# Weights arrive transposed, in one transfer a head: scaled and cast on ScalarE, subtracted on GpSimd

## Chip, core and metric

One core of a Trainium2 chip runs the kernel. The time is device microseconds (us) of one execution; of several runs the median counts. Engines: TensorE (PE), VectorE (DVE), ScalarE (ACT), GpSimd (POOL), and the SP queue, which starts the DMA transfers.

## What is computed

A transformer block in fp32: layer norm, causal attention with 16 heads of 128 columns and a residual, then layer norm, eight summed 256x256 factors, a bias and a residual. x is 2048 rows of 256.

```python
def _L0_attn_ref(x, W_K, W_Q, W_V, W_O):
    k = jnp.einsum('ihd,bpd->biph', W_K, x)
    q = jnp.einsum('ihd,bpd->biph', W_Q, x)
    v = jnp.einsum('ihd,bpd->biph', W_V, x)
    scores = jnp.einsum('biph,biqh->biqp', k, q)
    mask = jnp.tril(jnp.ones((pos, pos), dtype=x.dtype))
    masked = scores * mask - jnp.float32(10000000000.0) * (1.0 - mask)
    attn = jax.nn.softmax(masked / jnp.sqrt(jnp.float32(d_head)), axis=-1)
    z = jnp.einsum('biqp,biph->biqh', attn, v)
    ...
    out = jnp.einsum('df,bqf->bqd', W_O, z_flat)
x = x + _L0_attn_ref(_layernorm(x, axis=-1), W_K, W_Q, W_V, W_O)
x = x + _L0_ffn_ref(_layernorm(x, axis=-1), factors, bias)
```

## The kernel before

Every fp32 product is made of three fp16 products: an operand a is split into a_hi (its fp16 cast) and a_lo (what the cast left), and hi x hi, lo x hi and hi x lo are summed in PSUM. So each operand has a `_hi` that ScalarE writes and a `_lo` that another engine gets by subtraction.

Attention goes head by head, and a head has 16 slots, one for each tile of 128 query rows, in the order `ORDER`: 9, 6, 8, 7, 15, 0, 14, 1, 13, 2, 12, 3, 10, 5, 11, 4. Tile t has (t + 1) x 128 columns of keys. In slot k TensorE makes the scores of tile k (lines 601 to 607), one *piece* of the next head's preparation, the values of the tile six slots back (549 to 551) and the output of the one seven back (619 to 621). VectorE takes the row maximum (942, 944) and the bias of the exponential (950). ScalarE, one slot late, casts the probabilities to p_hi (731) and takes the exponential (741). GpSimd subtracts to p_lo (429). SP transposes p_hi and p_lo by DMA (384). Each engine has its own queue and runs it strictly in its written order; semaphores alone tie the queues together. Two heads, 32 slots, are one pass of a hardware loop, from slot 7 of one head to slot 6 of the one after next, with an unrolled piece ahead and behind.

The weights of the next head are worked into those slots, one piece each, through the one PSUM bank `m_ps`:

```python
    PIECES = [("max", 0), ("spread", 0), ("wqk", 0), ("k", 0), ("q", 0), ("k", 1), ("q", 1), ("wvo", 0)]
    for c in range(2, NC):
        PIECES += [("k", c), ("q", c)]
    PIECES += [("v", c) for c in range(NC)]
```

Slot 14 of the head before takes the largest absolute weight of each partition (`amax`, 797). Slot 0 (`max`) and slot 1 (`spread`) make of it a power of two for each matrix, `w_scale` (815 to 809, by way of the 4 columns `top_diag`, 817). Slot 2 (`wqk`) transposes the query and key weights on TensorE, 4 times 128x128 in fp32 (458); ScalarE scales and casts them out of PSUM to `w_hi` (661, 662) and VectorE subtracts to `w_lo` (830). Slots 3 to 6 make keys and queries of the first 1024 rows (466), slot 7 (`wvo`) does for the value and output weights what slot 2 did (664, 665, 830), slots 8 to 11 make the other keys and queries and 12 to 15 the values (475). The four weight matrices of a head come in four transfers of 128 KB (354, 355), which SP starts in slot 9, two heads ahead of their use.

Ahead of slot 0 of head 0 is a prologue: the rows of x are normalised (347) in four chunks of 512, transposed on TensorE (489), and head 0's pieces are made between them. Its reciprocal roots are polished on GpSimd (`newton`, 336 to 343), which then sums the factors (418).

Of the kernel before, what the change touches and what calls it, by code (L numbers as in the profile page):

```python
# [30 lines left out]
def preln_attention_ffn(nc, x, w_k, w_q, w_v, w_o, factors, bias, out):  # L31
    S, D = x.shape[1], x.shape[2]
    H, Dh = w_k.shape[0], w_k.shape[1]
# [32 lines left out]
    assert NP == QT  # L66
    WQK, WVO = (PIECES.index((w, 0)) for w in ("wqk", "wvo"))
# [52 lines left out]
    def pieces_before(it, k):  # L120

        if isinstance(it, int) and 2 * it + k // QT + 1 >= H:
            return NP * H
        return it * (2 * NP) + (NP * (k // QT + 1) + k % QT)

    def piece_of(it, k):

        return None if isinstance(it, int) and 2 * it + k // QT + 1 >= H else k % QT
# [5 lines left out]
    def hi_pieces_before(it, k):  # L134
        if isinstance(it, int) and 2 * it + k // QT + 1 >= H:
            return (NP - 2) * H
        return hi_pieces(it, k, k % QT - 1)
# [42 lines left out]
    with ExitStack() as ctx:  # L180
# [13 lines left out]
        w_raw = sb("w_raw", [P, 4, D], F32)  # L194
        w_hi = sb("w_hi", [P, 3, KD, P], F16)
# [58 lines left out]
        def head0_place(j):  # L254
# [5 lines left out]
            return NC if what == "wvo" else "mzom"[c] if what == "v" else "m"  # L260
# [5 lines left out]
        def head0_before(j):  # L266

            needs = WVO + 1 if PIECES[j][0] == "v" else WQK + 1 if PIECES[j][0] in "kq" else 0
            return max([needs] + [i + 1 for i in range(j) if head0_place(i) == head0_place(j)])
# [27 lines left out]
        scale_step = sem("scale_step")  # L297
        piece_full = sem("piece_full")
# [28 lines left out]
        wo_dram = w_o.rearrange("(k p) (i h) -> p k i h", p=P, h=Dh)  # L327
# [23 lines left out]
        def _(sp):  # L351
            def load_weights(head):
                for j, w in enumerate((w_q, w_k, w_v)):
                    sp.dma_start(w_raw[:, j, :], w[bass.ds(head, 1)].rearrange("i h d -> h (i d)")).then_inc(w_loaded, 16)
                sp.dma_start(w_raw[:, 3, :].rearrange("p (k h) -> p k h", k=KD),
                             wo_dram[:, :, bass.ds(head, 1), :].rearrange("p k i h -> p k (i h)")).then_inc(w_loaded, 16)
# [8 lines left out]
            sp.wait_ge(piece_full, WVO + 1)  # L365
            load_weights(1)

            def slot(it, k):
# [16 lines left out]
                if k % QT == WVO + 2 and k < SLOTS and not (isinstance(it, int) and 2 * it + k // QT + 2 >= H):  # L385
                    sp.wait_ge(piece_full, pieces(it, k, WVO))
# [9 lines left out]
        def _(pool):  # L396
# [13 lines left out]
            for c in range(NC):  # L410
                newton(nc.gpsimd, pool, c, c * TPC, (c + 1) * TPC, X_SCALE)


# [7 lines left out]
            def slot(it, k):  # L421
                if exists(it, k):
# [23 lines left out]
        def _(pe):  # L446
            mm = nc.tensor.matmul

            def piece(j, m_ps=m_ps[:, :]):
# [48 lines left out]
            def head0_piece(j):  # L498
                what, c = PIECES[j]
                if what in "kq":  # L500
                    pe.wait_ge(xt_hi_done, KD * (c + 1))
                    pe.wait_ge(xt_lo_done, KD * (c + 1))
                if head0_before(j):
# [8 lines left out]
            head0_piece(1)  # L512
            head0_piece(2)
            turn_x(0)
            head0_piece(3)
            turn_x(1)
            head0_piece(4)
            head0_piece(5)
            turn_x(2)
            head0_piece(6)  # L520
            head0_piece(7)
            head0_piece(8)
            turn_x(3)
            head0_piece(9)
            head0_piece(10)
            head0_piece(11)
# [83 lines left out]
            def output(it, k):  # L610

                ko = k - LAG_OUT
                if exists(it, ko):
                    pe.wait_ge(z_hi_ready, tiles(it, ko))
                    pe.wait_ge(z_lo_ready, tiles(it, ko))
                    if exists(it, ko - 1):
                        pe.wait_ge(acc_added, tiles(it, ko - 1))
                    zp, hp = par(ko), hpar(ko)
# [4 lines left out]
            def next_piece(it, k):  # L623
                j = piece_of(it, k)
                if j is not None:
                    pe.wait_ge(piece_hi_done, hi_pieces_before(it, k))
                    pe.wait_ge(piece_lo_done, pieces_before(it, k))
                    if j == 0:
                        pe.wait_ge(amax_ready, it * 2 + (k // QT + 2))
                    piece(j)  # L630
# [23 lines left out]
        def _(act):  # L654
            def piece_hi(j, hp, full, m_ps=m_ps):
# [4 lines left out]
                if what == "wqk":  # L660
                    nc.scalar.mul(w_hi[:, 0, :, :], m_ps[:, 0:D], w_scale[:, 0:1])
                    nc.scalar.mul(w_hi[:, 1, :, :], m_ps[:, D:2 * D], w_scale[:, 1:2]).then_inc(piece_hi_done, 1)
                elif what == "wvo":
                    nc.scalar.mul(w_hi[:, 2, :, :], m_ps[:, 0:D], w_scale[:, 2:3])
                    nc.scalar.mul(wo_hi[:, hp, :], m_ps[:, D:2 * D], w_scale[:, 3:4]).then_inc(piece_hi_done, 1)
                else:
                    if what == "v":
                        dst = v_hi[:, hp, c * TPC:(c + 1) * TPC, :]
                    else:
                        dst = (k_hi if what == "k" else q_hi)[:, hp, c * BANK:(c + 1) * BANK]  # L670
                    nc.scalar.mul(dst, m_ps[:, :], QKV_DOWN).then_inc(piece_hi_done, 1)  # L671
# [18 lines left out]
            head0_hi(0)  # L690
            head0_hi(1)
            first_std(1)
            head0_hi(2)
            xt_hi_part(0)
            first_std(2)
            head0_hi(3)
            xt_hi_part(1)
# [344 lines left out]
```

## Time and profile before

| | us |
|---|---|
| Median of three runs | 1202.77 |
| Lowest and highest run | 1197.71, 1203.87 |
| The profiled execution | 1203.9 |
| its span in the trace | 1202.0 |

The profile shows one execution: how long each engine was busy, what each waited for, and when each instruction ran. Times within it are microseconds from the start of its span, durations of single instructions nanoseconds where marked so. Idle time before an instruction stands in square brackets with the engine that ended it. The granted clock is the share of its full speed that TensorE was given.

### The profile page before, as it was taken

The page shows a single profiled execution, that of the slowest core. Times are in us where ns is not written, and L with a number is a line of the kernel's source. Part 1 is how long each engine was busy: PE and PEld are TensorE (multiplying, and loading weights), DVE is VectorE, ACT ScalarE, POOL GpSimd, SP SyncE. Part 2 cuts the span into 40 slices and gives each one's busy share as a digit, 9 for nine tenths or more (in the row PEclk, how much of TensorE's full clock was granted, in tenths as well). Part 3 has the DMA queues.
Part 4 walks back from the last instruction along what each step waited for, and adds up shares of the span by engine and source line. Part 5 has one row for each costly group of instructions (what it writes and reads, how often), then busy time and mean ns, then how long its engine had stood idle before and what let it go on. Part 6 is the DMA issues. An engine that isn't in the chain of part 4 may idle for free.

```text
span 1202.0 us, 33389 instructions
## 1 busy us (share of the span) xinstructions
PE 1141.3 (95%) x12104; PEld 850.6 (71%) x12104; DVE 940.8 (78%) x2568; ACT 746.8 (62%) x1068; POOL 599.7 (50%) x307
## 2 busy tenths in 40 slices
PE   6689999999999999999999999999999999999887
PEld 4357777686867768677776867677686777777675
DVE  6577878687777878678786887778786787877885
ACT  3375766576665666567665766666665675766752
POOL 1454545454554545445454545545454455556551
PEclk8899999999999999999999999999999999999998
DMA  5159888788886978779787887868777797878961
GB/s 162 40 102 156 131 146 144 128 140 138 142 136 130 138 143 135 127 137 139 140 144 123 140 138 142 140 131 137 141 139 125 134 143 138 145 129 138 154 131 50
DMA packets 591489, 159.71 MB, mean 133 GB/s; under 512 B 574816, under 2 KB 591328, under 8 KB 591328
## 3 DMA queue, kind: packets, MB, share of 16 engines
q1 hardware_dynamic: 591328, 157.49, 74.6%
q8 instruction: 110, 1.80, 0.6%
q14 instruction: 51, 0.42, 0.2%
HBM read 12.71 MB, written 2.10 MB: 12 GB/s over the span
## 4 chain that ended last, share of the span: by engine, by line
PE 89%; DVE 6%; ACT 3%; issue 2%; DMA 0%; SPq 0%; POOL 0%; ACTq 0%; DVEq 0%
PE m_ps L466 13%; PE z_ps L549 10%; PE s_ps L601 10%; PE z_ps L550 10%; PE z_ps L551 10%; PE s_ps L602 9%; PE s_ps L603 9%; PE m_ps L475 7%; PE o_ps L619 2%; PE o_ps L620 2%; PE o_ps L621 2%; ACT prob L741 2%; PE m_ps L458 1%; PE s_ps L607 1%; DVE prob L347 1%
## 5 line engine op out<-in xcount | busy, mean ns | idle before, releaser
L429 POOL TENSOR_TENSOR p_lo<-prob,p_hi 128x1280 f16<-128x1280 f32 (+15 forms) x256 | 574.5, 2254 | 547.7 <-ACT p_hi L731 547.7
L549 PE MATMUL z_ps<-pt_hi,v_hi 128*128 128x128 f16 x2176 | 394.3, 220 | 6.3 <-DVE z_lo L978 6.3
L550 PE MATMUL z_ps<-pt_lo,v_hi 128*128 128x128 f16 x2176 | 394.2, 220 | 0.0
L551 PE MATMUL z_ps<-pt_hi,v_lo 128*128 128x128 f16 x2176 | 394.1, 220 | 0.0
L741 ACT ACTIVATE prob<-s_ps,exp_bias,c_score 128x1280 f32<-128x1280 f32 (+15 forms) x256 | 323.3, 1263 | 44.6 <-DVE exp_bias L950 44.6
L731 ACT CAST p_hi<-prob 128x1280 f16<-128x1280 f32 (+15 forms) x256 | 279.7, 1093 | 1.3
L601 PE MATMUL s_ps<-k_hi,q_hi 128*128 128x512 f16 (+3 forms) x640 | 223.2, 349 | 18.9 <-issue 15.7
L549 PEld LDWEIGHTS z_ps<-pt_hi,v_hi 128*128 128x128 f16 x2176 | 215.8, 99 | 25.6 <-issue 9.6
L550 PEld LDWEIGHTS z_ps<-pt_lo,v_hi 128*128 128x128 f16 x2176 | 214.5, 99 | 15.5
L602 PE MATMUL s_ps<-k_lo,q_hi 128*128 128x512 f16 (+3 forms) x640 | 223.4, 349 | 0.0
L944 DVE TENSOR_REDUCE neg_max<-s_ps 128x1 f32<-128x640 f32 (+7 forms) x256 | 192.6, 752 | 38.3 <-issue 24.0
L603 PE MATMUL s_ps<-k_hi,q_lo 128*128 128x512 f16 (+3 forms) x640 | 220.8, 349 | 0.0
L551 PEld LDWEIGHTS z_ps<-pt_hi,v_lo 128*128 128x128 f16 x2176 | 214.6, 99 | 0.0
L942 DVE TENSOR_REDUCE neg_max_half<-s_ps 128x1 f32<-128x1024 f32 x128 | 156.1, 1220 | 20.8 <-PE s_ps L603 18.0
L959 DVE SCALAR_TENSOR_TENSOR acc<-o_ps,out_scale,acc 128x256 f32<-128x256 f32 x256 | 121.7, 475 | 10.7 <-PE o_ps L621 8.5
L601 PEld LDWEIGHTS s_ps<-k_hi,q_hi 128*128 128x128 f16 x640 | 62.9, 98 | 67.5 <-issue 17.3
L671 ACT ACTIVATE q_hi<-m_ps 128x512 f16<-128x512 f32 x60 | 35.8, 597 | 115.2 <-PE m_ps L466 115.2
L972 DVE TENSOR_SCALAR z_hi<-z_ps 128x128 f16<-128x128 f32 x256 | 72.5, 283 | 41.1 <-PE z_ps L551 39.3
L603 PEld LDWEIGHTS s_ps<-k_hi,q_lo 128*128 128x128 f16 x640 | 63.0, 98 | 58.3 <-issue 0.6
L671 ACT ACTIVATE v_hi<-m_ps 128x512 f16<-128x512 f32 x62 | 37.0, 597 | 99.4 <-PE m_ps L475 99.4
L671 ACT ACTIVATE k_hi<-m_ps 128x512 f16<-128x512 f32 x60 | 35.8, 597 | 100.0 <-PE m_ps L466 100.0
L602 PEld LDWEIGHTS s_ps<-k_lo,q_hi 128*128 128x128 f16 x640 | 62.8, 98 | 45.3 <-issue 0.3
(136 smaller groups left out, 1772.7 us busy)
## 6 DMA issues: line engine op xcount, KB each, us to landing
pt_hi<-p_hi SPq DMA_TRANSPOSE x256, 3.9
pt_lo<-p_lo SPq DMA_TRANSPOSE x256, 3.7
acc<-in_L_attn_x SPq DMA_DIRECT2D x4, 512.0 KB, 6.2
w_raw<-in_L_attn_W_Q SPq DMA_DIRECT2D x16, 128.0 KB, 3.0
w_raw<-in_L_attn_W_K SPq DMA_DIRECT2D x16, 128.0 KB, 2.4
w_raw<-in_L_attn_W_V SPq DMA_DIRECT2D x16, 128.0 KB, 2.4
w_raw<-in_L_attn_W_O SPq DMA_DIRECT2D x16, 128.0 KB, 3.1
f_raw<-in_L_ffn_factors SPq DMA_DIRECT2D x1, 2048.0 KB, 12.1
```

The costliest lines, as they stand in the source:

```text
L429: nc.gpsimd.tensor_tensor(out=p_lo[:, pp, cols], in0=prob[:, pp, cols], in1=p_hi[:, pp, cols], op=ALU.subtract).then_inc(p_lo_ready, 1)
L466: last = mm(m_ps[:, :], wt[:, m, kd, :], xt[:, kd, c * BANK:(c + 1) * BANK], start=(n == 0), stop=(n == 3 * KD - 1))
L549: mm(z_ps[:, 0:P], v_hi[:, hp, b, :], pt_hi[:, pt, b0 + b, :], start=(b == 0), stop=False)
L550: mm(z_ps[:, 0:P], v_hi[:, hp, b, :], pt_lo[:, pt, b0 + b, :], start=False, stop=False)
L551: last = mm(z_ps[:, 0:P], v_lo[:, hp, b, :], pt_hi[:, pt, b0 + b, :], start=False, stop=(b == n - 1))
L601: mm(s_ps[:, b0 + b, 0:w], q_hi[:, hp, tq], k_hi[:, hp, ks], start=True, stop=False)
L602: mm(s_ps[:, b0 + b, 0:w], q_hi[:, hp, tq], k_lo[:, hp, ks], start=False, stop=False)
L603: last = mm(s_ps[:, b0 + b, 0:w], q_lo[:, hp, tq], k_hi[:, hp, ks], start=False, stop=(b < nb - 1))
L731: nc.scalar.copy(p_hi[:, pp, cols], prob[:, pp, cols]).then_inc(p_hi_ready, 1)
L741: nc.scalar.activation(prob[:, p_place(k), columns(k)], s_ps[:, :, :].rearrange("p b n -> p (b n)")[:, b0 * BANK:b0 * BANK + w], ACT.Exp, ...
L942: v.tensor_reduce(neg_max_half[:, pp:pp + 1], s_flat[:, 0:split], AX.X, ALU.max, negate=True)
L944: v.tensor_reduce(neg_max[:, pp:pp + 1], s_flat[:, split:w], AX.X, ALU.max, negate=True).then_inc(max_done, 1)
```

## The change

The four weight matrices are laid out anew ahead of the launch: query, key and value transposed, and the output matrix sliced by head, all of one head side by side, so that one transfer of 512 KB brings a head's weights as TensorE wants them. The pieces `wqk` and `wvo` are gone from all engines. ScalarE scales the four matrices into a new fp32 buffer `w_s`, casts the first three to `w_hi` at once (slot 2) and the fourth to `wo_hi` in slot 8. GpSimd subtracts to `w_lo`, 768 columns, ahead of p_lo of slot 1, and to `wo_lo` ahead of p_lo of slot 7. Four new semaphores carry this. The key, query and value pieces keep slots 3 to 6 and move from 8 to 15 one slot up, to 7 to 14. Slots 2 and 15 have no piece.

```diff
-    PIECES = [("max", 0), ("spread", 0), ("wqk", 0), ("k", 0), ("q", 0), ("k", 1), ("q", 1), ("wvo", 0)]
-    for c in range(2, NC):
+    PIECES = [("max", 0), ("spread", 0)]
+    for c in range(NC):
         PIECES += [("k", c), ("q", c)]
     PIECES += [("v", c) for c in range(NC)]
...
+    WQKV_SLOT, WO_SLOT, LOAD_SLOT = 2, LAG_OUT + 1, LAG_OUT + 2
+    SLOT_PIECE = [0, 1, None] + list(range(2, NP))
+    SLOT_PIECE += [None] * (QT - len(SLOT_PIECE))
...
-                for j, w in enumerate((w_q, w_k, w_v)):
-                    sp.dma_start(w_raw[:, j, :], w[bass.ds(head, 1)].rearrange("i h d -> h (i d)")).then_inc(w_loaded, 16)
-                sp.dma_start(w_raw[:, 3, :].rearrange("p (k h) -> p k h", k=KD),
-                             wo_dram[:, :, bass.ds(head, 1), :].rearrange("p k i h -> p k (i h)")).then_inc(w_loaded, 16)
+                sp.dma_start(w_raw[:, :, :], weights[bass.ds(head, 1)].rearrange("i p j d -> p (i j) d")).then_inc(w_loaded, 16)
...
+            def qkv_lo(done):
+                pool.wait_ge(w_hi_done, done)
+                nc.gpsimd.tensor_tensor(out=w_lo[:, :, :, :].rearrange("p j k h -> p (j k h)"),
+                                        in0=w_s[:, 0:3, :].rearrange("p j d -> p (j d)"),
+                                        in1=w_hi[:, :, :, :].rearrange("p j k h -> p (j k h)"), op=ALU.subtract).then_inc(w_lo_done, 1)
+
+            def o_lo(hp, done):
+                pool.wait_ge(w_hi_done, done)
+                nc.gpsimd.tensor_tensor(out=wo_lo[:, hp, :], in0=w_s[:, 3, :], in1=wo_hi[:, hp, :],
+                                        op=ALU.subtract).then_inc(w_lo_done, 1)
...
+            first_newton(0)
+            first_newton(1)
+            qkv_lo(1)
+            first_newton(2)
+            first_newton(3)
+            o_lo(0, 2)
...
+                if k % QT == WQKV_SLOT - 1 and exists(it, k) and prepares(it, k):
+                    qkv_lo(it * 4 + (2 * (k // QT) + 3))
+                if k % QT == WO_SLOT - 1 and exists(it, k) and prepares(it, k):
+                    o_lo(1 - hpar(k), it * 4 + (2 * (k // QT) + 4))
...
-                elif what in ("wqk", "wvo"):
-                    for b in range(4):
-                        last = nc.tensor.transpose(m_ps[:, b * P:(b + 1) * P],
-                                                   w_raw[:, 2 * (what == "wvo") + b // 2, (b % 2) * P:(b % 2 + 1) * P],
-                                                   ident32[:, :])
...
+                    if j == 2:
+                        pe.wait_ge(w_hi_done, it * 4 + (2 * (k // QT) + 3))
+                        pe.wait_ge(w_lo_done, it * 4 + (2 * (k // QT) + 3))
                     piece(j)
...
+            def qkv_hi(count, before):
+
+                act.wait_ge(w_scale_ready, count)
+                if before is not None:
+                    act.wait_ge(w_lo_done, before)
+                for j in range(4):
+                    last = nc.scalar.mul(w_s[:, j, :], w_raw[:, j, :], w_scale[:, j:j + 1])
+                last.then_inc(w_scaled, 1)
+                act.wait_ge(w_scaled, count)
+                nc.scalar.copy(w_hi[:, :, :, :].rearrange("p j k h -> p (j k h)"),
+                               w_s[:, 0:3, :].rearrange("p j d -> p (j d)")).then_inc(w_hi_done, 1)
+
+            def o_hi(hp):
+
+                nc.scalar.copy(wo_hi[:, hp, :], w_s[:, 3, :]).then_inc(w_hi_done, 1)
...
                     piece_hi(j, 1 - hpar(k), pieces(it, k, j))
+                if k % QT == WQKV_SLOT and exists(it, k) and prepares(it, k):
+                    qkv_hi(it * 2 + (k // QT + 2), it * 4 + (2 * (k // QT) + 2))
+                if k % QT == WO_SLOT and exists(it, k) and prepares(it, k):
+                    act.wait_ge(out_full, tiles(it, k - WO_SLOT))
+                    o_hi(1 - hpar(k))
```

The order of instructions on two engines, at slots 1 to 3 of head 0, where head 1 is prepared; every later head has the same order there. Line numbers are those of each kernel. First ScalarE before, from the exponential of slot 1 (896 columns) to that of slot 2 (1152) and the first keys:

```order
L741 ACTIVATE prob,row_sum<-s_ps,exp_bias,c_score 128x896
L661 ACTIVATE w_hi<-m_ps,w_scale 128x256
L662 ACTIVATE w_hi<-m_ps,w_scale 128x256
L731 CAST p_hi<-prob 128x896
L741 ACTIVATE prob,row_sum<-s_ps,exp_bias,c_score 128x1152
L671 ACTIVATE k_hi<-m_ps 128x512
```

The two instructions between the exponential and p_hi read the transposed weights out of PSUM. ScalarE now, over the same stretch:

```order
L785 ACTIVATE prob,row_sum<-s_ps,exp_bias,c_score 128x896
L709 ACTIVATE w_s<-w_raw,w_scale 128x256 x4
L712 CAST w_hi<-w_s 128x768
L775 CAST p_hi<-prob 128x896
L785 ACTIVATE prob,row_sum<-s_ps,exp_bias,c_score 128x1152
L701 ACTIVATE k_hi<-m_ps 128x512
```

Five instructions stand there in place of two, all from SBUF to SBUF, and they come ahead of p_hi of slot 1. GpSimd before, the subtractions of slots 0 to 4:

```order
L429 TENSOR_TENSOR p_lo<-prob,p_hi 128x1280
L429 TENSOR_TENSOR p_lo<-prob,p_hi 128x896
L429 TENSOR_TENSOR p_lo<-prob,p_hi 128x1152
L429 TENSOR_TENSOR p_lo<-prob,p_hi 128x1024
L429 TENSOR_TENSOR p_lo<-prob,p_hi 128x2048
```

Now one more stands ahead of p_lo of slot 1:

```order
L464 TENSOR_TENSOR p_lo<-prob,p_hi 128x1280
L426 TENSOR_TENSOR w_lo<-w_s,w_hi 128x768
L464 TENSOR_TENSOR p_lo<-prob,p_hi 128x896
L464 TENSOR_TENSOR p_lo<-prob,p_hi 128x1152
L464 TENSOR_TENSOR p_lo<-prob,p_hi 128x1024
```

The subtraction of the weights has come to GpSimd, between the subtractions of slots 0 and 1.

## Rows read from the trace of the kernel before

**Rows 1.** The page's busy time of each engine, share, instructions:

```profile
PE 1141.3 (95%) x12104; PEld 850.6 (71%) x12104; DVE 940.8 (78%) x2568; ACT 746.8 (62%) x1068; POOL 599.7 (50%) x307
```

**Rows 2.** Whom TensorE waited for, 78 to 1057 us: total, times, longest:

```profile
PE s_ps L601 <- issue: 15.7, 6, 2.8
```

**Rows 3.** TensorE's timeline, two heads: start us, us, line, output<-inputs, count:

```profile
263.74 0.22 PE L607 MATMUL s_ps<-mask_b,ident_b 128*128 128x128 bf16 x1
...
266.51 0.61 PE L458 MATMUL m_ps<-ident,w_raw 128*128 128x128 f32 x4
266.95 0.22 PE L549 MATMUL z_ps<-pt_hi,v_hi 128*128 128x128 f16 x1
...
270.47 0.59 PE L466 MATMUL m_ps<-xt_hi,w_hi 128*128 128x512 f16 x2
...
1035.53 0.61 PE L458 MATMUL m_ps<-ident,w_raw 128*128 128x128 f32 x4
...
1039.50 0.59 PE L466 MATMUL m_ps<-xt_hi,w_hi 128*128 128x512 f16 x2
```

**Rows 4.** VectorE's timeline in slots 0 and 1 of the first of these heads:

```profile
262.23 0.62 DVE L817 TENSOR_SCALAR top_diag<-ident,top 128x4 f32<-128x4 f32 x1
...
264.00 1.09 DVE L944 TENSOR_REDUCE neg_max<-s_ps 128x1 f32<-128x896 f32 x1
...
265.69 0.17 DVE L809 RECIPROCAL w_scale<-w_inv 128x4 f32<-128x4 f32 x1
```

**Rows 5.** ScalarE's timeline in slots 1 and 2 of that head:

```profile
265.37 1.10 ACT L741 ACTIVATE prob<-s_ps,exp_bias,c_score 128x896 f32<-128x896 f32 x1 [0.55 <-DVE exp_bias L950]
266.37 0.19 ACT L741 ACTIVATION_READ_ACCUMULATOR prob<-s_ps,exp_bias,c_score 128x1 f32 x1
267.15 0.48 ACT L661 ACTIVATE w_hi<-m_ps,w_scale 128x256 f16<-128x256 f32 x1 [0.59 <-PE m_ps L458]
267.52 0.47 ACT L662 ACTIVATE w_hi<-m_ps,w_scale 128x256 f16<-128x256 f32 x1
267.88 0.94 ACT L731 CAST p_hi<-prob 128x896 f16<-128x896 f32 x1
```

**Rows 6.** GpSimd's timeline in slots 0 and 1 of that head:

```profile
264.91 2.62 POOL L429 TENSOR_TENSOR p_lo<-prob,p_hi 128x1280 f16<-128x1280 f32 x1 [0.72 <-ACT p_hi L731]
268.90 1.89 POOL L429 TENSOR_TENSOR p_lo<-prob,p_hi 128x896 f16<-128x896 f32 x1 [1.37 <-ACT p_hi L731]
```

**Rows 7.** Groups by line and shape: count, busy us, mean ns, idle before, releaser:

```profile
L741 ACT ACTIVATE prob<-s_ps,exp_bias,c_score 128x256 f32<-128x256 f32 x16 | 9.2, 576 | 0.0
L731 ACT CAST p_hi<-prob 128x768 f16<-128x768 f32 x16 | 13.2, 824 | 0.0
L731 ACT CAST p_hi<-prob 128x256 f16<-128x256 f32 x16 | 6.4, 397 | 0.0
L661 ACT ACTIVATE w_hi<-m_ps,w_scale 128x256 f16<-128x256 f32 x16 | 7.6, 476 | 10.5 <-PE m_ps L458 10.5
...
L429 POOL TENSOR_TENSOR p_lo<-prob,p_hi 128x768 f16<-128x768 f32 x16 | 26.4, 1649 | 9.0 <-ACT p_hi L731 9.0
```

**Rows 8.** Timelines of ScalarE and TensorE in slots 1 to 3 of head 0:

```profile
62.26 0.19 ACT L741 ACTIVATION_READ_ACCUMULATOR prob<-s_ps,exp_bias,c_score 128x1 f32 x1
...
65.45 0.59 PE L466 MATMUL m_ps<-xt_hi,w_hi 128*128 128x512 f16 x2 [0.87 <-DVE w_lo L830]
```

**Rows 9.** VectorE's timeline in the prologue:

```profile
14.64 0.84 DVE L830 SCALAR_TENSOR_TENSOR w_lo<-m_ps,w_scale,w_hi 128x256 f16<-128x256 f32 x2
15.40 1.37 DVE L347 TENSOR_SCALAR prob<-acc,mean_var,rstd 128x256 f32<-128x256 f32 x4
...
32.06 5.35 DVE L347 TENSOR_SCALAR prob<-acc,mean_var,rstd 128x256 f32<-128x256 f32 x4 [1.16 <-POOL rstd L343]
```

**Rows 10.** Two loop passes: us, busy of PE, PEld, DVE, ACT, POOL, granted clock, DMA:

```profile
218.13:357.00 138.87, 136.08 (x1494) 101.64 (x1494) 110.53 (x303) 90.31 (x128) 71.78 (x32) 1.00 0.81 138
357.00:497.40 140.40, 137.72 (x1494) 103.11 (x1494) 110.84 (x302) 90.21 (x128) 71.80 (x32) 0.99 0.80 136
```

More of the change, by code:

```diff
@@ L28, with preln_attention_ffn @@
 EXPONENT_BITS = 0x7F800000
-def preln_attention_ffn(nc, x, w_k, w_q, w_v, w_o, factors, bias, out):
+def preln_attention_ffn(nc, x, weights, factors, bias, out):
     S, D = x.shape[1], x.shape[2]
-    H, Dh = w_k.shape[0], w_k.shape[1]
+    H, Dh = weights.shape[0], weights.shape[1]
     R = factors.shape[0]
@@ L123, in pieces_before @@
             return NP * H
-        return it * (2 * NP) + (NP * (k // QT + 1) + k % QT)
+        return pieces(it, k, sum(j is not None for j in SLOT_PIECE[:k % QT]) - 1)
     def piece_of(it, k):
-        return None if isinstance(it, int) and 2 * it + k // QT + 1 >= H else k % QT
+        return None if isinstance(it, int) and 2 * it + k // QT + 1 >= H else SLOT_PIECE[k % QT]
     def hi_pieces(it, k, j):
@@ L136, in hi_pieces_before, with heads, prepares, loads @@
             return (NP - 2) * H
-        return hi_pieces(it, k, k % QT - 1)
+        return hi_pieces(it, k, sum(j is not None for j in SLOT_PIECE[:k % QT]) - 1)
+    def heads(it, k):
+        return it * 2 + (k // QT + 1)
+    def prepares(it, k):
+        return not (isinstance(it, int) and 2 * it + k // QT + 1 >= H)
+    def loads(it, k):
+        return not (isinstance(it, int) and 2 * it + k // QT + 2 >= H)
     def exists(it, k):
@@ L259, in head0_place @@
                 return (2 * c + (what == "q")) % 4
-            return NC if what == "wvo" else "mzom"[c] if what == "v" else "m"
+            return "mzom"[c] if what == "v" else "m"
         def head0_bank(j):
@@ L266, in head0_before @@
         def head0_before(j):
-            needs = WVO + 1 if PIECES[j][0] == "v" else WQK + 1 if PIECES[j][0] in "kq" else 0
-            return max([needs] + [i + 1 for i in range(j) if head0_place(i) == head0_place(j)])
+            return max([0] + [i + 1 for i in range(j) if head0_place(i) == head0_place(j)])
         def ffn_banks(i):
@@ L659, in piece_hi @@
                 act.wait_ge(piece_full, full)
[L660 to L665, printed above, removed]
-                else:
[L667 to L671, printed above, removed]
+                if what == "v":
+                    dst = v_hi[:, hp, c * TPC:(c + 1) * TPC, :]
+                else:
+                    dst = (k_hi if what == "k" else q_hi)[:, hp, c * BANK:(c + 1) * BANK]
+                nc.scalar.mul(dst, m_ps[:, :], QKV_DOWN).then_inc(piece_hi_done, 1)
+            def qkv_hi(count, before):
[10 more added lines that the diff above has]
+                nc.scalar.copy(wo_hi[:, hp, :], w_s[:, 3, :]).then_inc(w_hi_done, 1)
             def xt_hi_part(c):
@@ L1022, in _, with packed_weights @@
                 result(i - 1)
-_INS = ["L0_attn_x", "L0_attn_W_K", "L0_attn_W_Q", "L0_attn_W_V", "L0_attn_W_O", "L0_ffn_factors", "L0_ffn_bias"]
+_INS = ["L0_attn_x", "weights", "L0_ffn_factors", "L0_ffn_bias"]
+def packed_weights(w_q, w_k, w_v, w_o):
+    H, Dh, D = w_q.shape
+    qkv = [w.reshape(H, Dh, D // P, P).transpose(0, 3, 2, 1).reshape(H, P, D) for w in (w_q, w_k, w_v)]
+    return np.stack(qkv + [w_o.reshape(D, H, Dh).transpose(1, 2, 0)], axis=2)
 def kernel(**inputs):
@@ L1032 @@
     nc = Bacc("TRN2", target_bir_lowering=False, num_devices=1)
+    laid = dict(inputs)
+    laid["weights"] = packed_weights(*(np.asarray(inputs[f"L0_attn_W_{w}"]) for w in "QKVO"))
     arrays, args = {}, []
     for name in _INS:
-        a = np.ascontiguousarray(inputs[name])
+        a = np.ascontiguousarray(laid[name])
         arrays[f"in_{name}"] = a
```

84 lines of the change are left out of this document (40 added, 44 removed).

## The prediction

> **What bounds the kernel now.** The busy line comes first: TensorE works 95% of the span, VectorE 78%, ScalarE 62%, GpSimd 50% [rows 1]. A busy TensorE may still wait for others inside its share, so the second view is who TensorE waited for while heads are worked on steadily (78 to 1057 us): one row is all there is, six stops for its own issue, 15.7 us together, one at each start of a loop pass [rows 2]. In 979 us TensorE waits for no other engine. There a TensorE instruction taken out is worth its own time, and a wait put in costs its own length: the change does both, so it is read in the few slots of one head where both lie. Before 78 us the engines wait for each other in turn, and those stretches are read apart.
>
> **What is taken off TensorE.** Per head two groups of four fp32 transposes go. In slot 2 of a steady head the group starts at 266.51 us and the next instruction at 266.95 [rows 3]: 0.44 us, 0.88 us per head. The group of slot 7 is the same instruction on the same shape. Heads 2 to 15 are prepared in the steady part: 14 x 0.88 = 12.3 us. Head 1's second group also lies there, 0.44. Head 0's eight lie in the prologue, where TensorE waits for VectorE, and count nothing. The key, query and value products only move one slot up in the second half of a head, slot 15 keeping none.
>
> **What the removed steps hid: the new wait in slot 3.** Before, w_hi and w_lo were made from PSUM in slot 2 by two ScalarE and two VectorE instructions, and TensorE found them ready at slot 3. Now ScalarE queues four scalings, a cast of 768 columns, and only then GpSimd subtracts 768 columns; the first key product waits for that. The chain goes link by link, on the steady head of the rows:
> - VectorE can start the row maximum of slot 1 only when TensorE's scores of slot 1 end (263.96 [rows 3]; it starts at 264.00 [rows 4]). The exponential of slot 1 starts at 265.37 on ScalarE and its read-out ends at 266.56 [rows 5]; w_scale is there from 265.86 [rows 4], so ScalarE's own queue is the later one. The scalings start at about 266.46, since neighbours there overlap by some 0.1 (267.15 + 0.48 against 267.52).
> - Four scalings of 128x256 from SBUF with a scale per partition: no such instruction stands in the trace. From below, the cast of 256 columns out of SBUF, which has no such scale, 0.397 us [rows 7]; from above, the exponential of 256 columns with scale and bias per partition, 0.576 [rows 7]. I take the scaling of 256 columns out of PSUM with the same w_scale, 0.476, starting every 0.37 [rows 5, 7], as it differs by its source alone. Three starts and one whole: 3 x 0.37 + 0.48 = 1.59 (bounds 1.30 and 1.99). Done at 268.05.
> - The cast waits for the last scaling (I allow 0.05) and takes 0.82 for 768 columns [rows 7]: 268.92.
> - GpSimd is free: its subtraction of slot 0 ends at 267.53 [rows 6]. It starts 0.08 after ScalarE (268.82 to 268.90 [rows 5, 6]) and needs 1.65 for 768 columns [rows 7]: 270.65. TensorE follows 0.1 later: 270.75.
> - TensorE reaches the key product at 270.47 today [rows 3]; without the slot's transposes at 270.03. It waits **0.72 us**, with the bounds of the scalings 0.43 to 1.12.
>
> By the Trainium skill (ScalarE: Activation LUTs, What ACT_TABLE_LOAD costs) an activation takes 186 ns plus 0.833 ns a column, 93 ns more for a per-partition operand, and neighbours overlap by 93 ns. That estimate makes a scaling 492 ns and the wait 0.82 us, and so 14 heads lose 1.4 us more than by the row. The trace agrees on the cast of 256 columns: 397 ns against its 399.
>
> All from the slot's scores on is tied to TensorE's own clock, so the wait does not get eaten up by TensorE arriving earlier: slot 15's missing product brings scores, maxima and wait forward alike. One link can come late, VectorE: its 4-column top_diag in slot 0 took 0.62 us, while it was free to start row_max of slot 1 only about 0.1 us before the scores were done [rows 4]. I add 0.1 for it: 0.8 a head. The distance from transposes to key product is the same at the last head (1035.53 to 1039.50 [rows 3]) as at the one read, 3.97 and 3.96, so 14 x 0.8 = 11.2 us.
>
> **What lies behind that wait.** On ScalarE the burst stands ahead of p_hi of slot 1 and the exponential of slot 2, which end about 1.0 us later than at 267.88 and after [rows 5]; the scores that reuse their bank are two slots on. On GpSimd p_lo of slot 1 comes 1.7 us later; its transposes are read five slots on. Slot 7's key product waits for wo_lo no more; wo_hi and wo_lo are made in slot 8 and first read in the next head. VectorE is rid of four instructions a head, which gives nothing while it isn't the bound. On the SP queue one weight transfer replaces four at the same slot 9 and lands well ahead of its reader in slot 14. I cost all these at nothing; the cover is five slots and more.
>
> **Head 1, in the filling pipeline.** TensorE has no values to work on here, and already waits 0.87 us for w_lo at 65.45 [rows 8]. The read-out of slot 1's exponential ends at 62.45 [rows 8]; the same chain from 62.35 (1.59 + 0.05 + 0.82 + 0.08 + 1.65 + 0.1) ends at 66.64: 1.2 us later than today. Nothing fills that. With its slot 7 group gone, +0.75.
>
> **Prologue.** Four normalisations on VectorE take 1.37 us at 15.40, but 5.35 at 32.06 [rows 9], where GpSimd's adds run: each is held for one of them. Now a 1.65 us subtraction stands by the second group. Held behind it, VectorE's next step, for which TensorE waits there, comes about 0.6 later, since the two removed subtractions ahead of it (0.84 us at 14.64 [rows 9]) make up some; not held, 0.7 earlier. Near the end one short GpSimd instruction replaces one long add in the other group, about 0.6 back. Between -0.7 and +0.6; I take 0.
>
> **The clock.** A loop pass with the granted clock at 1.00 takes 138.87 us, the next, whose stop was followed by the lower of the two levels (1.2 and 2.4 GHz), 0.99 in the mean, 140.40 [rows 10]: 1.5 us. Five of the six passes look like the second. A pass of another length could change that either way: -7.5 to +1.5. I take 0; waits of 0.8 are far shorter than the stops of up to 2.8 [rows 2].
>
> **Sum.** -12.3 + 11.2 + 0.75 + 0 + 0 = -0.35 us on the profiled execution, 1203.9: 1203.5. The median of the runs, 1202.77, is 1.1 lower: **1202.4**. The expected gain is real on TensorE and is given back one slot later.
>
> **Rivals.**
> - *The wait doesn't bind*: the scalings run faster than any row, or the weights are ready from elsewhere. Then TensorE's 12.3 + 0.9 us all show: about 1189.6. Against it: cast and subtraction alone, 0.82 + 1.65, plus the shortest scalings already reach past 270.03. Chance 0.12.
> - *Slower, VectorE held by GpSimd*: more of GpSimd's work, and slot 15 without a product, let top_diag in slot 0 fall behind a whole subtraction; rows 9 show holds of about 1.3 us each. VectorE was only 0.1 us early, so every further 0.1 adds 1.4 us over 14 heads. With a wait of 1.3 us a head the change costs 14 x 0.42 + 0.75 = 6.6 us: about 1209, and it decides for slower from there. Chance 0.16. The Trainium skill (SBUF — State Buffer, Who interferes with whom) has the mechanism: the two engines share a port pair, one instruction holds it to its end and the other blocks wholly; the held normalisations agree.
> - *Fewer low-clock starts of a pass*: with three to five of them gone, -4.5 to -7.5: 1195 to 1198. Chance 0.10.
> That the transposes stay is no rival: no instruction of theirs is left in the program.
>
> **How the numbers follow.** The forecast has 0.62. Its own range is 14 x (0.45 to 1.15 less 0.88) and the small terms: 1196.5 to 1207. The range reaches over the low-clock case and most of the slower one: 1196 to 1210; what is left out is the first rival and the far end of the second. A measurement of this kernel can tell about 0.5%, 6 us, from no change. Faster by more: the first rival and half of the third, 0.18; slower by more: the second and a little of the forecast's end, 0.17; within: 0.65.
>
> **What would show it.** TensorE's waits in the steady part should have one new row, 14 times about 0.8 us, at the key product behind GpSimd's w_lo. ScalarE's four scalings should read 0.40 to 0.50 us each, GpSimd's w_lo 1.65. TensorE's busy time should fall by some 12 us at most the same span. No such wait, or under 0.4 us, means the first rival; over 1.3 with VectorE late at row_max of slot 1, the second; passes whose lengths differ by 1.5 us, the third. The forecast would be wrong in kind if the new wait stood elsewhere, at slot 8 or at the load of weights.

## The result, and the profile after

| | us |
|---|---|
| Before, median of four runs | 1200.8 |
| Changed, median of four runs | 1219.69 (1216.44 to 1221.13) |
| Ratio | 1.015, 95% interval 1.012 to 1.018 |
| The profiled execution's span, before and changed | 1202.0 and 1219.2 |

The change made the kernel 18.9 us slower. The forecast was 1202.4 with a range up to 1210: wrong, and on the side that had the least chance.

The page's busy line of the changed kernel, against [rows 1]:

```profile
PE 1137.6 (93%) x11976; PEld 836.3 (69%) x11976; DVE 922.8 (76%) x2504; ACT 766.4 (63%) x1100; POOL 635.1 (52%) x339
```

(PEld is TensorE's loading of weights.) TensorE has 128 products fewer, and its busy time is 3.7 us lower where the span is 17.2 longer: TensorE stands still for longer. Whom it waited for from 78 to 1075 us (total, times, longest; "issue" means that it waited for nothing that the profile shows), where [rows 2] had one row:

```profile
PE s_ps L632 <- issue: 15.2, 6, 2.8
PE z_ps L580 <- issue: 13.7, 6, 2.8
PE m_ps L496 <- POOL w_lo L426: 4.2, 14, 0.3
PE z_ps L580 <- DVE z_lo L1018: 2.7, 14, 0.2
```

The first row is the old one. The third is the wait that the prediction named, the fourth a small one that it did not. The second is the surprise: **six more stops for TensorE's own issue**, 13.7 us, one behind each of the six jumps back to the loop's top, its first instruction. The loop has seven passes; the first, which is entered without a jump, has neither stop. Two passes, from top to top, with the columns of [rows 10] and the GB/s that the transfers moved:

```profile
221.56:363.12 141.56, 136.77 (x1478) 100.36 (x1479) 108.67 (x294) 92.67 (x132) 76.23 (x36) 0.99 0.75 135
363.12:506.34 143.22, 137.58 (x1478) 101.30 (x1479) 108.67 (x294) 92.67 (x132) 76.23 (x36) 0.98 0.77 134
```

The passes are 2 to 3 us longer than those of [rows 10]. Here is the start of the second, TensorE's timeline in the changed kernel (start, length, line, operation, output<-inputs; in brackets the idle time before):

```profile
363.12 0.28 PE L632 MATMUL s_ps<-k_hi,q_hi 128*128 128x256 f16 x1 [2.60 <-issue]
...
364.38 1.06 PE L496 MATMUL m_ps<-xt_hi,w_lo 128*128 128x512 f16 x2
367.56 0.27 PE L580 MATMUL z_ps<-pt_hi,v_hi 128*128 128x128 f16 x1 [2.12 <-issue]
```

The same place in the kernel before:

```profile
358.86 0.28 PE L601 MATMUL s_ps<-k_hi,q_hi 128*128 128x256 f16 x1 [2.83 <-issue]
...
359.28 1.06 PE L458 MATMUL m_ps<-ident,w_raw 128*128 128x128 f32 x4
360.13 0.31 PE L549 MATMUL z_ps<-pt_hi,v_hi 128*128 128x128 f16 x1
```

Both kernels stop ahead of the pass's first product. The changed one restarts, runs 24 instructions, and stops again between the key product of slot 7 and the first value product, although what that product reads had long been there. The granted clock falls as well. Stretches of this pass and of the next one in the changed kernel, with the columns as above:

```profile
360.50:363.10 2.60, 0.02 (x1) 0.00 (x0) 0.74 (x4) 0.79 (x2) 0.03 (x1) 1.00 0.80 116
364.36:367.56 3.20, 1.08 (x3) 0.18 (x2) 1.33 (x3) 2.08 (x2) 0.00 (x0) 0.50 0.21 41
367.56:371.18 3.62, 3.62 (x26) 2.96 (x27) 1.02 (x5) 0.75 (x3) 3.35 (x1) 0.50 0.83 71
371.18:375.00 3.82, 3.82 (x29) 2.20 (x28) 2.71 (x6) 0.39 (x1) 0.47 (x1) 1.00 0.90 181
508.20:510.51 2.31, 0.00 (x1) 0.03 (x1) 1.28 (x3) 2.28 (x3) 0.00 (x0) 1.00 0.12 19
511.13:514.53 3.40, 3.40 (x21) 2.17 (x19) 1.22 (x5) 0.00 (x0) 3.27 (x1) 0.50 0.96 105
514.55:518.00 3.45, 3.45 (x29) 2.12 (x28) 2.52 (x4) 0.51 (x2) 0.00 (x0) 1.00 0.94 184
```

And in the kernel before, behind the one stop of its pass:

```profile
359.21:362.61 3.40, 3.40 (x28) 3.15 (x26) 1.33 (x4) 2.23 (x3) 0.00 (x0) 0.50 0.74 84
```

In the first of the two passes the clock is full through the first stop and at 0.50 (the lower level, 1.2 GHz) from 364.36 us through the second stop and 3.6 us behind it. In the next it is full through both stops, and products run at 0.50 for 3.4 us behind the second, no longer than behind the one stop of the kernel before. So a second stop costs its idle time, and in one of the two passes a longer stretch at half speed too.

**What TensorE ran out of.** The trace also lists the packets that bring instructions. On TensorE's queue each has 16,384 bytes (start in us, length in ns):

```
before : 356.38 (964)   360.70 (1009)                    first product of the pass 358.86, no second stop
changed: 360.47 (1148)  364.71 (1093)  369.74 (995)      first product of the pass 363.12, restart at 367.56
```

Behind the jump to the loop's top a packet arrives ahead of the first product, and the next one 1.6 to 1.8 us after it. Theory: at the jump TensorE fetches the block of code that holds the loop's top; it can go on with the next block only some 4 us after the restart; if the top lies near the end of its block, TensorE runs out before that. Why the next packet starts so late is not shown. The Trainium skill (Runtime: NRT & Kernel Launch, Instruction fetch mechanics) states that code is fetched in blocks of 16 KiB (256 instructions) and that a taken branch out of the blocks at hand forces a fetch and a stall; the 16,384 byte packets agree. The program has 706 TensorE instructions ahead of the loop before and 676 now: the twelve transposes of the prologue and the first slots (two instructions each) and six waits are gone. The loop's top moved back by 30. Where the blocks begin is inferred: if the stop after the 24th instruction marks a block's end, the top moved from 6 instructions behind a block's start to 24 ahead of it.

### The profile page after: what moved, and what is told of

Same layout as the page of the kernel before. It is cut to its first block, busy times and chain, and to the rows that moved or that the text cites. A ratio compares the mean times of both kernels' runs of the same rounds, so it can differ in the third digit from the quotient of the medians.

```text
span 1219.2 us, 33263 instructions
## 1 busy us (share of the span) xinstructions
PE 1137.6 (93%) x11976; PEld 836.3 (69%) x11976; DVE 922.8 (76%) x2504; ACT 766.4 (63%) x1100; POOL 635.1 (52%) x339
## 4 chain that ended last, share of the span: by engine, by line
issue 47%; POOL 32%; PE 11%; DVE 6%; ACT 2%; POOLq 1%; DMA 1%; SPq 0%; ACTq 0%; DVEq 0%
POOL p_lo L464 31%; PE m_ps L496 1%; POOL w_lo L426 1%; PE z_ps L580 1%; PE s_ps L632 1%; PE s_ps L634 1%; PE s_ps L633 1%; PE z_ps L582 1%; PE z_ps L581 1%; DVE prob L364 1%; DVE neg_max L984 1%; DVE stats L830 1%; DVE neg_max_half L982 1%; PE s_ps L496 1%; ACT prob L785 1%
## 5 line engine op out<-in xcount | busy, mean ns | idle before, releaser
L580 PE MATMUL z_ps<-pt_hi,v_hi 128*128 128x128 f16 x2176 | 394.5, 220 | 22.6 <-issue 13.7
L632 PE MATMUL s_ps<-k_hi,q_hi 128*128 128x512 f16 (+3 forms) x640 | 225.8, 353 | 17.9 <-issue 15.2
L999 DVE SCALAR_TENSOR_TENSOR acc<-o_ps,out_scale,acc 128x256 f32<-128x256 f32 x256 | 121.8, 476 | 22.9 <-PE o_ps L655 20.7
L880 DVE SCALAR_TENSOR_TENSOR k_lo<-m_ps,k_hi 128x512 f16<-128x512 f32 x60 | 41.5, 691 | 57.2 <-ACT k_hi L701 57.1
```

The source lines that it names most:

```text
L580: mm(z_ps[:, 0:P], v_hi[:, hp, b, :], pt_hi[:, pt, b0 + b, :], start=(b == 0), stop=False)
L632: mm(s_ps[:, b0 + b, 0:w], q_hi[:, hp, tq], k_hi[:, hp, ks], start=True, stop=False)
L999: v.scalar_tensor_tensor(acc[:, t, :], o_ps[:, 0:D], out_scale[:, ko % 8:ko % 8 + 1], acc[:, t, :], ALU.mult, ALU.add).then_inc(acc_added, 1)
```

## Experiments

"Padding" below means this line in TensorE's program, at a place in the prologue where it idles. Each pair of these waits, for a semaphore that was up long before, becomes one instruction.

**1. Only the place of the loop's top.** The changed kernel with 30 instructions of padding: 706, as before.

```diff
+            for _ in range(60):
+                pe.wait_ge(consts_ready, CONSTS)
             turn_x(3)
```

> The changed kernel with 30 instructions more on TensorE ahead of its head loop (already fulfilled waits, issued in idle time of the prologue), so that TensorE has as many instructions ahead of the loop as in the kernel before (706, the changed kernel 676). Nothing in the loop differs. Theory (instruction fetch): each of the six loop starts loses its second stop of 1.2 to 2.84 us, in all about 14 us, and the time falls from 1219.7 to 1202 to 1205 us. Rival (the second stop is a wait for data, which the change made later): the loop's data are as late as before, the six stops stay, 1219 to 1221 us.

Measured: **1201.12 us** (median of 10), ratio to before 0.9996 (0.9974 to 1.0018). TensorE's waits in the steady part:

```profile
PE s_ps L634 <- issue: 15.3, 6, 2.7
PE m_ps L496 <- POOL w_lo L426: 4.3, 14, 0.3
PE z_ps L582 <- DVE z_lo L1020: 2.5, 14, 0.2
```

Two of its passes from top to top, with the columns as above:

```profile
221.08:360.04 138.96, 135.22 (x1479) 100.03 (x1479) 108.35 (x294) 92.72 (x132) 76.24 (x36) 1.00 0.78 137
360.04:498.92 138.88, 135.23 (x1479) 100.01 (x1479) 108.38 (x294) 92.72 (x132) 76.24 (x36) 1.00 0.79 138
```

Thirty instructions that do nothing make the kernel 18.6 us faster. The second stops are gone, and the two waits of each head are as they were. In these two passes the granted clock is 1.00 and TensorE's products take 135.2 us in place of 136.8 to 137.6; the three passes behind them, 139.9 to 140.4 us long, are at 0.99. From the first of the six tops to the last a pass takes 139.7 us in the mean (221.08 to 919.49), in the changed kernel 142.8 (221.56 to 935.65): of the 3.1 us between them some 2.3 are the second stop (13.7 / 6), and for the rest the same products take longer, 137.1 us a pass against 136.2. That rest comes from the passes in which the two traces differ in their clock: over the third to fifth pass, all at 0.99, products take 137.0 and 136.8 us, and the second stops (2.3 to 2.8 us) are nearly all of the 2.9 between the passes' lengths. A wait for data could not have gone away like this, as no datum comes earlier.

**2. The same on the kernel before, the other way round.** It gets 15 warm-up products fewer ahead of all work, 30 instructions: 676.

```diff
-WARM_UP = 24
+WARM_UP = 9
```

> The kernel before with 9 instead of 24 rounds of warm-up matmuls ahead of the work, so that TensorE has 676 instructions ahead of its loop, as in the changed kernel; all weight transposes stay on TensorE. Theory (instruction fetch): a second stop of 2 to 3 us appears in each loop start, some 24 instructions into the pass, and the kernel before becomes as slow as the changed one, 1214 to 1219 us against 1200.8. Rival (data): no new stop, 1199 to 1203 us, whatever the shorter warm-up does to the first few us.

Measured: **1222.34 us** (median of 4), ratio 1.017 (1.013 to 1.020). Its waits in the steady part:

```profile
PE z_ps L549 <- issue: 16.4, 6, 3.2
PE s_ps L601 <- issue: 15.6, 6, 2.9
```

TensorE's timeline at the start of one pass:

```profile
364.96 1.06 PE L458 MATMUL m_ps<-ident,w_raw 128*128 128x128 f32 x4
368.66 0.26 PE L549 MATMUL z_ps<-pt_hi,v_hi 128*128 128x128 f16 x1 [2.64 <-issue]
```

All the weight work is still where it was, and the kernel before becomes even slower than the changed one. The shorter warm-up itself costs little: the first of the six passes behind a jump starts at 220.38, against 219.95. The expectation had up to 1219; the stops sum to 16.4 us where the changed kernel has 13.7, since the transposes that run ahead of the stop here are shorter than the key product.

**3. A third place.** The changed kernel with 12 instructions of padding (`range(24)`): 688, so that the top lies 12 ahead of the block's end.

> The changed kernel with 12 instructions more on TensorE ahead of the loop (688). Theory (instruction fetch): the second stop comes 12 instructions earlier in each pass (after the 12th instead of the 24th), in the middle of the key product, and since the next block lands at a fixed time after the restart (about 4.1 us), it is longer, about 3.6 us instead of 2.4; 1224 to 1228 us. Rival (data): stop in the same place, 1219 to 1221 us.

Measured: **1229.18 us** (median of 4), ratio 1.023 (1.019 to 1.027), a little above the 1228 expected. The second stops in the view of waits:

```profile
PE m_ps L496 <- issue: 20.2, 6, 3.7
```

TensorE's timeline at the start of one pass:

```profile
366.05 0.28 PE L634 MATMUL s_ps<-k_hi,q_hi 128*128 128x256 f16 x1 [2.52 <-issue]
...
370.08 1.01 PE L496 MATMUL m_ps<-xt_hi,w_hi 128*128 128x512 f16 x2 [3.47 <-issue]
```

The stop has moved ahead of the key product, between the weight load of that product, the 12th instruction of the pass, and the product itself: there is no wait in the program there at all. Where the stop begins follows the instruction count; when it ends hardly does. From the first product to the restart:

```
changed kernel (stop after the 24th): 4.44 4.44 4.17 4.44 4.69 4.44 us
experiment 3   (stop after the 12th): 4.30 4.02 4.01 4.01 4.26 3.99 us
experiment 2   (stop after the 24th): 4.15 4.12 4.09 3.85 4.11 4.13 us
```

3.9 to 4.7 us in all three. What is lost is this time less the work that fits ahead of the stop.

**4. What became of the removed transposes.** The changed kernel, padded to 706, with four fp32 transposes put back at the end of slot 2 of each head; nobody reads their result.

```diff
                 next_piece(it, k)
+                if k % QT == WQKV_SLOT and exists(it, k) and prepares(it, k):
+                    pe.wait_ge(piece_lo_done, pieces_before(it, k))
+                    for b in range(4):
+                        nc.tensor.transpose(m_ps[:, b * P:(b + 1) * P], ident32[:, :], ident32[:, :])
                 values(it, k - LAG_PV, 0)
```

> The changed kernel with four fp32 transposes of the 32-bit identity put back at the end of slot 2 of each head (where the last four weight transposes stood; their result is read by nobody), and 22 waits ahead of the loop so that TensorE has 706 instructions there as in the kernel before. Theory (the two new waits per head, for GpSimd's w_lo and VectorE's z_lo, took back what the removal gave): the 14 x 0.44 = 6.2 us of transposes fill what are waits in the padded changed kernel, so the time is that of the kernel with 30 waits within 2 us, 1202 to 1206 us. Rival (TensorE's work alone sets the pass): 6 us above that kernel, 1208 to 1212 us.

Measured: **1202.24 us** (median of 10), 1.1 us above experiment 1, with ranges of 7 us each. In the steady part the wait for z_lo is gone and that for w_lo has shrunk from 4.3:

```profile
PE m_ps L496 <- POOL w_lo L426: 2.9, 14, 0.2
```

So 14 x 0.44 = 6.2 us of work on TensorE cost about 1 us, less than these ranges can tell from nothing: what the change takes off TensorE in slot 2 becomes the two waits.

**5 and 6. No jump on TensorE at all.** Its loop is written out, in the changed kernel (5) and in the one before (6); the other engines keep theirs.

```diff
-            run_slots(pe, slot)
+            for it in range(PAIRS - 1):
+                for k in range(0 if it == 0 else PRO, PRO + SLOTS):
+                    slot(it, k)
+            for k in range(PRO, SLOTS + LAG_OUT):
+                slot(PAIRS - 1, k)
```

> The changed kernel with TensorE's loop over pairs of heads written out (no jump on TensorE; the other four engines keep their loops, the order of work is the same). Theory (instruction fetch after the jump): both stops of each loop start vanish, the new one (13.7 us of idle time in six passes) and the one that the kernel before had already (15.2 us), and with them the low granted clock right behind a stop: 1179 to 1191 us. Rival (the stop at the loop's top is made by data or by another engine's loop, only the second is fetch): 1200 to 1205 us.

> The kernel before with TensorE's loop written out in the same way. Theory: its stops at the loop's top (15.7 us in six passes) vanish, 1178 to 1188 us. Beside the unrolled changed kernel it shows what the change itself is worth without any loop start: theory (the sum of the prediction, plus the wait for z_lo that the removed transposes had hidden), the two within 3 us of each other; rival (the removal of 12.3 us of transposes comes out once the fetch is gone), the changed one 6 us or more faster.

Measured: **1184.54 us** for the changed kernel (median of 4, ratio to before 0.986, 0.982 to 0.989) and **1189.32 us** for the one before (0.990, 0.987 to 0.994). Neither has a stop for issue on TensorE left in the steady part, so the old stop at the top was the jump's as well. But the kernel before missed its expectation by 1.3 us, and the two are 4.8 apart, where 3 at most were expected. Its largest wait on TensorE in the steady part says why:

```profile
PE m_ps L466 <- DVE wo_lo L834: 8.5, 6, 2.1
```

VectorE's timeline in the same kernel, at the start of a pass:

```profile
358.67 0.42 DVE L948 TENSOR_REDUCE neg_max<-s_ps 128x1 f32<-128x256 f32 x1 [3.66 <-issue]
...
359.65 0.47 DVE L834 SCALAR_TENSOR_TENSOR wo_lo<-m_ps,w_scale,wo_hi 128x256 f16<-128x256 f32 x1
```

VectorE has a loop of its own and stops at its top too, for 3.7 us. As long as TensorE stopped there too, no wait for it stood in the view [rows 2]. In the changed kernel, whose VectorE has no weights to subtract there, the same wait is shorter:

```profile
PE m_ps L496 <- DVE k_lo L884: 4.0, 6, 1.9
```

The difference of the two waits, 4.5 us, is about the difference of the times.

**7. The wait for w_lo.** The changed kernel, padded to 706, with the weights' conversion split: ScalarE casts the key and query weights, 512 columns, then the value weights; GpSimd subtracts 512 columns where it subtracted 768, and the value part only later, right ahead of the output weights. The first value product waits for semaphores of its own.

```diff
-                nc.scalar.copy(w_hi[:, :, :, :].rearrange("p j k h -> p (j k h)"),
-                               w_s[:, 0:3, :].rearrange("p j d -> p (j d)")).then_inc(w_hi_done, 1)
+                nc.scalar.copy(w_hi[:, 0:2, :, :].rearrange("p j k h -> p (j k h)"),
+                               w_s[:, 0:2, :].rearrange("p j d -> p (j d)")).then_inc(w_hi_done, 1)
+                nc.scalar.copy(w_hi[:, 2, :, :].rearrange("p k h -> p (k h)"), w_s[:, 2, :]).then_inc(v_hi_w, 1)
...
+            def v_lo_weights(count):
+                pool.wait_ge(v_hi_w, count)
+                nc.gpsimd.tensor_tensor(out=w_lo[:, 2, :, :].rearrange("p k h -> p (k h)"), in0=w_s[:, 2, :],
+                                        in1=w_hi[:, 2, :, :].rearrange("p k h -> p (k h)"), op=ALU.subtract).then_inc(v_lo_w, 1)
...
+                    v_lo_weights(it * 2 + (k // QT + 2))
                     o_lo(1 - hpar(k), it * 4 + (2 * (k // QT) + 4))
```

> The changed kernel with TensorE padded to the loop start of the kernel before (706 instructions ahead of it), and the weights' conversion split: ScalarE casts the key and query weights (512 columns) and then the value weights (256), GpSimd subtracts the 512 in slot 3 as before but the value part later, ahead of the output weights' subtraction; the value product waits for its own semaphores. Theory (the conversion's length sets k0's wait of 0.47 us a head): cast and subtraction are some 0.25 and 0.5 us shorter, the wait vanishes, 14 x 0.47 = 6.6 us less than with the padding alone (1201): 1193 to 1197 us. Rival (another wait of the same length takes its place, VectorE's or GpSimd's lateness): 1200 to 1203 us.

Measured: **1192.87 us** (median of 6), ratio to before 0.992 (0.989 to 0.994). Of the steady waits these are left:

```profile
PE s_ps L646 <- issue: 15.7, 6, 2.8
PE z_ps L594 <- DVE z_lo L1036: 2.6, 14, 0.2
```

The wait for w_lo is gone, as expected, and the kernel is 8.3 us faster than experiment 1 (beside runs of the kernel before that are 0.6 apart). Shown is that the length of the conversion set that wait. The gain is larger than the 14 x 0.47 = 6.6 us expected, and the median 0.1 us under the expected range; the runs of the two kernels spread over 4 and 7 us, so the 1.7 us more are not clear of noise.

**8. Split, and TensorE's loop written out.**

> The split conversion together with TensorE's loop written out (no padding needed). Theory: the two gains add, 6 us under the unrolled changed kernel, 1172 to 1185 us. Rival (with the stops gone the other engines are the bound): no faster than the unrolled changed kernel.

Measured: **1178.56 us** (median of 5), ratio 0.980 (0.977 to 0.983), 6.0 under experiment 5, where the split alone gained 8.3 over experiment 1: the gains add, nearly in full.

**9 and 10. The change without any loop start.** The loops of TensorE and of VectorE are written out, in the kernel before (9) and in the changed one (10).

> The kernel before with the loops of TensorE and of VectorE written out. With TensorE's alone written out, TensorE still waited 8.5 us in six passes for VectorE's wo_lo, right behind VectorE's own stop of 3.8 us at its loop start. Theory (VectorE's stop is the same fetch): this wait goes, 1179 to 1183 us. Rival (VectorE is late for another reason): as with TensorE's alone, 1187 to 1191 us.

> The changed kernel with the loops of TensorE and of VectorE written out. With TensorE's alone, it waited 4.0 us in six passes for VectorE's k_lo at the same place. Theory: this goes, 1179 to 1183 us, and without any loop start on the two engines the kernel before and the changed one are equal within 3 us (the change itself is worth nothing, as the sum of the prediction had it). Rival (the 12.3 us of removed transposes come out now): the changed one 6 us or more faster.

Measured: **1178.02 us** before (median of 4; 1 us below what was expected) and **1178.95 us** changed (median of 4). The ratios to the kernel as it was are 0.981 (0.977 to 0.985) and 0.982 (0.978 to 0.985). The steady part of the changed one:

```profile
PE m_ps L503 <- POOL w_lo L433: 4.2, 14, 0.3
PE z_ps L587 <- DVE z_lo L1025: 2.5, 14, 0.2
```

In the kernel before, TensorE has no wait there that the view lists: with VectorE's loop the wait of 8.5 us for it went as well, as the theory had it. This is the comparison that the prediction meant to make: with no loop start of these two engines in the way **the change is worth nothing that can be measured**, +0.9 us on 1178. TensorE's busy time falls by 10.0 us (1130.7 to 1120.7), and yet the 13 heads from the mask product (the last product of the scores) of slot 1 in head 1 to that in head 14 take 884.3 us before (125.60 to 1009.89) and 884.2 changed (127.73 to 1011.96).

**11 and 12. The best versions.** The split conversion with these two loops written out (11), and with those of all five engines (12).

> The changed kernel with the split conversion and the loops of TensorE and of VectorE written out. Theory: the wait of 3.9 us for VectorE's k_lo goes here too, 1173 to 1176 us against 1178.6 with TensorE's loop alone written out. Rival: no change, 1177 to 1180 us.

> The same with the loops of all five engines written out. ScalarE, GpSimd and the transfer queue show no stop of their own behind which TensorE waits. Theory: within 2 us of the version with two loops written out. Rival (their jumps delay it too, unseen): 3 us or more faster; a second rival: longer code on five engines makes the fetches collide, and it is slower.

Measured: **1172.1 us** (median of 4, 1 us below what was expected) and **1169.72 us** (median of 4), ratios 0.976 (0.973 to 0.979) and 0.975 (0.971 to 0.978). The 2.4 us between them are more than the 2 expected and less than the rival's 3. That the two differ is not shown, since their ranges overlap; in their traces TensorE's wait for z_lo (2.6 us in 14 stops) is there in 11 and gone in 12, and why is not shown. The last is 31 us below the kernel before, and TensorE is busy for 96% of its span:

```profile
PE 1118.3 (96%) x11976; PEld 828.2 (71%) x11976; DVE 919.9 (79%) x2504; ACT 768.3 (66%) x1116; POOL 637.9 (55%) x355
```

## Why the prediction was wrong

**The steady head: right in sum, by two waits in place of one.** The timelines of the changed kernel's engines, put in order of time, in slots 1 to 3 of the head that [rows 3] show first:

```profile
270.45 0.19 ACT L785 ACTIVATION_READ_ACCUMULATOR prob<-s_ps,exp_bias,c_score 128x1 f32 x1
270.54 1.70 ACT L709 ACTIVATE w_s<-w_raw,w_scale 128x256 f32<-128x256 f32 x4
...
270.54 0.29 DVE L1018 SCALAR_TENSOR_TENSOR z_lo<-z_ps,z_hi 128x128 f16<-128x128 f32 x1
270.58 0.22 PE L638 MATMUL s_ps<-mask_b,ident_b 128*128 128x128 bf16 x1
270.98 0.22 PE L580 MATMUL z_ps<-pt_hi,v_hi 128*128 128x128 f16 x1 [0.19 <-DVE z_lo L1018]
...
272.27 0.83 ACT L712 CAST w_hi<-w_s 128x768 f16<-128x768 f32 x1
273.18 1.65 POOL L426 TENSOR_TENSOR w_lo<-w_s,w_hi 128x768 f16<-128x768 f32 x1 [1.72 <-ACT w_hi L712]
...
274.44 0.22 PE L638 MATMUL s_ps<-mask_b,ident_b 128*128 128x128 bf16 x1
274.97 0.59 PE L496 MATMUL m_ps<-xt_hi,w_hi 128*128 128x512 f16 x2 [0.31 <-POOL w_lo L426]
```

- The chain ran link by link as forecast. Four scalings took 1.70 us (1.59 forecast), the cast 0.83 (0.82), the subtraction 1.65 (1.65). One scaling is on average 496 ns:

```profile
L709 ACT ACTIVATE w_s<-w_raw,w_scale 128x256 f32<-128x256 f32 x64 | 27.1, 496 | 0.3 <-DVE w_scale L860 0.3
```

The row that I took had 476; the estimate from the Trainium skill (ScalarE: Activation LUTs, What ACT_TABLE_LOAD costs), 492, was the better one.
- The wait at the key product is 0.47 us from start to start (0.53 behind the mask product, where 0.06 is usual), not 0.8. TensorE now comes there later, since it already stopped in slot 2: the first value product waits for VectorE's z_lo, 0.40 behind the mask product in place of 0.05. The removed transposes had covered that z_lo, and "What the removed steps hid" looked only at the weights. The two waits give 0.82 a head, against a removal of 0.88: the chain sets when the key product starts, so what TensorE lost to z_lo came off the wait behind it. Experiment 4 shows it from the other side.
- Head 1 in the filling pipeline: the key product starts at 66.52, where [rows 8] has 65.45: 1.07 later, forecast 1.2.

```profile
66.52 0.59 PE L496 MATMUL m_ps<-xt_hi,w_hi 128*128 128x512 f16 x2 [2.74 <-POOL w_lo L426]
```

- The prologue's -0.7 to +0.6 was not measured by itself. With equal loop starts (experiment 1) the first pass behind a jump starts 1.1 us later than before, 221.08 against 219.95 in one trace each, near the 0.75 of head 1.
- "What lies behind that wait", costed at nothing, cost nothing: besides these two and the loop's stops no new wait stands in the steady part.

**The step that failed: the loop's start.** "I take 0", with bounds of -7.5 to +1.5, was the term for everything that a pass's start could do, and it had only the clock behind the stop in it. The six stops of [rows 2] were read as a fixed price of the loop. They are a price of the jump and of where the code lies: taking 30 instructions out of TensorE's program ahead of the loop moved the loop's top, by the theory to the end of a block of code, and a second stop came. That term was 18.6 us (1219.69 less 1201.12 of experiment 1): 13.7 idle in six passes; the rest is products that took longer where the clock was low, and how much of it the medians hold is not shown. The other terms came out between -0.8 (experiment 1 beside the runs of the kernel before, 1201.12 against 1201.95) and +0.9 (experiments 9 and 10), neither clear of nothing, where the sum had -0.35. The bounds of this term came from the only two kinds of pass in one trace, and both had their top in the same place.

**The rivals.** None of the three happened. A wait did bind, and no pass behind a jump was rid of its low clock. VectorE's top_diag of slot 0 took 0.90 us in place of 0.62, but the row maximum of slot 1 still started 0.04 us behind the scores (268.04 to 268.08), so the 0.1 a head allowed for it was not needed. The rival that said slower rested on another mechanism than the one that made the kernel slower. What misled was that the waits of the trace were all searched for an engine to blame, and the one row that blamed none was set aside as unchangeable.

## What to carry to other kernels

Here the stop for "issue" at the loop's top went with the jump, and whether a second one followed hung on the instruction count ahead of the loop: whoever adds or removes instructions there should first look whether a second stop has come or gone, and pad or write out the loop before judging the change. A step that is taken off the bounding engine may have been the cover of other waits than those of its own result: go through everything that the next instruction on that engine waits for. And where one engine's stop goes, look for another engine's at the same place, as its wait was hidden.

## What was not expected of the hardware

- 30 instructions that only wait for what is long there, in idle time, made a 1219.7 us kernel 18.6 us faster; 12 made it 9.5 us slower.
- After the jump TensorE worked off 12 or 24 instructions, stopped, and went on 3.9 to 4.7 us after its restart, whichever of the two it was.
- VectorE stops at its own loop's top for 3.7 us in the pass shown. While TensorE stopped too, TensorE had no wait for it; with TensorE's loop written out it waited 8.5 us behind it in the kernel before and 4.0 in the changed one.
- Writing out the loops of two engines gains 22.9 us on the kernel before (1178.02 against 1200.93 of the runs beside it), more than the 15.7 us of TensorE's stops: the low clock behind them goes too, and TensorE's busy time falls by 10.6 us (1141.3 to 1130.7).
